# A two-layer transformer stack on eight cores: where the last cross attention's keys are made, how its queries are tiled, and how the last stages hand over

## The edit

- First attention: POOL scales turn t's probabilities right behind the rotated halves of turn t + 2, where it scaled those of t + 1 at the end; ScalarE writes a turn's normed rows one turn later, behind the copy of the probabilities.
- Quantised product: the class `Context` does there what `cross1` did with the keys (projection, softmax over n, transposes, product with ctx, contraction with Wv Wo), two sequences at a time, in 8 units, and leaves the result in DRAM. The "whole up" step of 9 of the 11 tiles goes from ScalarE (7) and VectorE (2) to POOL.
- `down0`, `attend1`, `cross1`, `swiglu`: rows stay in SBUF (`head.xa`, `head.xb`); `latents` is part of `attend1`, its input weights are loaded in `down0`, the cross attention's in `attend1`. Eleven pieces of weights are decoded ahead of `swiglu` and three inside it, where all 14 were decoded ahead.
- `cross1`: only queries, in 8 units of two sequences with 1024 entries per row; POOL scales them where VectorE did.

```diff
@@
                 for t in TURNS:
                     if real(t - 1):
                         keep_probs(t - 1)
+                    if real(t - 2):
+                        norm.normed_on_scalar(act, t - 2)
                     if split_piece(t) is not None:
                         blocks.keep(act, split_piece(t), place())
                     if real(t + 2):
@@
                         pairs(t + 2)
                     if real(t + 1):
                         exps(t + 1)
-                    if real(t - 1):
-                        norm.normed_on_scalar(act, t - 1)
                     if split_piece(t) is not None:
                         act.wait_ge(blocks.whole_kept, split_piece(t) + 1)
                         blocks.high(act, split_piece(t))
+                norm.normed_on_scalar(act, NT)
             @block.vector
             def _(dve):
...
                 for t in TURNS:
                     if real(t + 2):
                         rotated(t + 2)
+                    if real(t):
+                        normalised(t)
                     if prepared(t - 1) is not None:
                         blocks.scaled(pool, prepared(t - 1))
                     if split_piece(t - 1) is not None:
                         blocks.low(pool, split_piece(t - 1))
                     if real(t - 1):
                         norm.root_and_shift(pool, t - 1, m_half)
-                    if real(t + 1):
-                        normalised(t + 1)
                 pool.wait_ge(blocks.low_kept, len(block_turns))
...
+class Context:
...
+    def load(self, sp):
+        sp.dma_start(self.w2k, self.w["qk"][:, 1, :]).then_inc(self.loaded, 16)
+        for i in range(NTL):
+            sp.dma_start(self.ct[:, i, :], rows(self.ctx, i)).then_inc(self.loaded, 16)
+        sp.dma_start(self.wv, self.w["v"]).then_inc(self.loaded, 16)
+        sp.dma_start(self.wo, self.w["o"]).then_inc(self.loaded, 16)
+    def store(self, sp):
+        sp.wait_ge(self.m_ready, 2 * NTL)
+        sp.dma_start(self.m_out, self.m_flat).then_inc(self.m_stored, 16)
...
+    def keys(self, pe, u):
+        i, n = divmod(u, self.NB)
+        if u == 0:
+            pe.wait_ge(self.loaded, self.LOADED)
+        if u == 1:
+            pe.wait_ge(self.wvo_ready, 1)
+        if u >= 2:
+            pe.wait_ge(self.ek_ready, 2 * (u - 1))
+        for b in range(2):
+            at = slice(S * b, S * b + S)
+            mm = pe.matmul(self.bank(u, b), self.w2k[at, n * P:(n + 1) * P], self.ct[at, i, :], start=True, stop=True)
+        mm.then_inc(self.k_done, 1)
...
+    def turn_keys(self, pe, u):
+        if u == 0:
+            pe.wait_ge(self.ctT_ready, NTL)
+        pe.wait_ge(self.ek_ready, 2 * u + 2)
+        for b in range(2):
+            if u > 0:
+                pe.wait_ge(self.ekT_ready, 2 * (u - 1) + b + 1)
+            for t in range(self.NB):
+                mm = pe.transpose(self.ps_t[:, b, t * P:(t + 1) * P], self.eks[b][u % 2][:, t * P:(t + 1) * P], self.ident[:, :])
+            mm.then_inc(self.k_turned, 1)
+    def add_keys(self, pe, u):
+        i, n = divmod(u, self.NB)
+        pe.wait_ge(self.ekT_ready, 2 * u + 2)
+        if n == 0 and i > 0:
+            pe.wait_ge(self.sums_ready, i)
+        for t in range(self.NB):
+            for b in range(2):
+                to = slice(S * b, S * b + S)
+                mm = pe.matmul(self.ps_s[to, n * P:(n + 1) * P], self.ctT[:, i, t, to], self.ekT[b][:, t, n * P:(n + 1) * P],
+                               start=t == 0, stop=t == self.NB - 1, tile_position=(0, S * b))
+        mm.then_inc(self.added, 1)
...
+    def exp_keys(self, act, u):
+        i, n = divmod(u, self.NB)
+        act.wait_ge(self.kmx_ready, u + 1)
+        for b in range(2):
+            if u >= 2:
+                act.wait_ge(self.k_turned, 2 * (u - 2) + b + 1)
+            self.nc.scalar.activation(self.eks[b][u % 2], self.bank(u, b), ACT.Exp, bias=self.kmx[:, u, b:b + 1],
+                                      accum_out=self.ksm[:, i, b, n:n + 1]).then_inc(self.ek_ready, 1)
+    def keep_turned(self, act, u):
+        i, n = divmod(u, self.NB)
+        for b in range(2):
+            act.wait_ge(self.k_turned, 2 * u + b + 1)
+            self.nc.scalar.copy(self.ekT[b][:, :, n * P:(n + 1) * P], self.ps_t[:, b, :].rearrange("p (t d) -> p t d", t=self.NB)
+                                ).then_inc(self.ekT_ready, 1)
...
+    def key_max(self, dve, u):
+        dve.wait_ge(self.k_done, u + 1)
+        self.nc.vector.tensor_reduce(self.kmx[:, u, :], self.ps_k[:, 2 * (u % 2):2 * (u % 2) + 2, :], AX.X, ALU.max, negate=True
+                                     ).then_inc(self.kmx_ready, 1)
...
+            return it in (0, 1)
...
+                sp.wait_ge(gate_done, N)
+                context.load(sp)
...
+                pe.wait_ge(up_kept, N + 2)
+                context.keys(pe, 0)
                 sq.turn_ends(pe, ends_of(1), ident)
+                context.combine(pe)
+                context.turn_ctx(pe)
+                context.keys(pe, 1)
+                pe.wait_ge(sq.step, 3)
+                for u in range(Context.UNITS):
+                    context.turn_keys(pe, u)
+                    if u + 2 < Context.UNITS:
+                        context.keys(pe, u + 2)
+                    context.add_keys(pe, u)
+                    if u == 6:
+                        context.contract(pe, 0, 0)
+                        context.contract(pe, 0, 1)
+                context.contract(pe, 1, 0)
+                context.contract(pe, 1, 1)
                 oq.turn_ends(pe, ends_of(0), ident)
...
                 for it in range(IT):
                     count_whole_gate(it)
+                    if it == 0:
+                        context.keep_combined(act)
+                        context.keep_ctx(act)
+                    if it == 6:
+                        context.keep_sums(act, 0)
+                    if 0 <= it - 2 < Context.UNITS:
+                        context.keep_turned(act, it - 2)
+                    if 0 <= it - 1 < Context.UNITS:
+                        context.exp_keys(act, it - 1)
                     if it >= 2:
                         count_whole_up(it)
-                    if not on_vector(it):
-                        whole_up(it)
+                context.keep_sums(act, 1)
...
+                context.key_max(dve, 0)
                 for it in range(IT):
-                    if it + 1 < IT and it + 1 > 1 and on_vector(it + 1):
-                        whole_up(it + 1)
                     multiply(it)
+                    if it + 1 < Context.UNITS:
+                        context.key_max(dve, it + 1)
+                    if it == IT - 2:
+                        context.inverse(dve, 0)
+                        context.keep_contracted(dve, 0, 0)
+                        context.keep_contracted(dve, 0, 1)
+                    if it == IT - 1:
+                        context.inverse(dve, 1)
+                        context.keep_contracted(dve, 1, 0)
+                        context.keep_contracted(dve, 1, 1)
                     product_least(it)
...
+                    if not on_vector(it):
+                        pool.wait_ge(ui_counted, it + 1)
+                        nc.gpsimd.tensor_scalar(up_again(it % AHEAD)[0:r, :], u_count[0:r, n, :], uq.get(uq.MINUS_ZERO)[0:r], 1.0,
+                                                ALU.add, ALU.mult).then_inc(u_ready, 1)
...
             @block.sync
             def _(sp):
-                sp.dma_start(xres[:, :], rows(x_in, 0)).then_inc(xres_in, 16)
-                for i in range(0, NTL - 1):
-                    sp.wait_ge(norm.y_ready, i + 3)
-                    sp.dma_start(xres[:, :], rows(x_in, i + 1)).then_inc(xres_in, 16)
-                    norm.store(sp, x_out, i, i + 1)
-                norm.store(sp, x_out, NTL - 1, NTL)
-                norm.all_stored(sp, NTL)
+                sp.dma_start(xres[:, :, :], x_in[0:OWN, :].rearrange("(t p) n -> p t n", p=P)).then_inc(xres_in, 16)
+                sp.wait_ge(m_stored, 16)
+                head.load(sp)
             @block.tensor
             def _(pe):
...
+class Head:
...
+    def load(self, sp):
+        w = self.w
+        from_down = w["down"].rearrange("(c p) (e h l) -> p c e h l", p=P, e=2, h=NKV1)
+        to_down = self.wdn.rearrange("p c (h e l) -> p c e h l", e=2, h=NKV1)
+        for c in range(DC):
+            for e in range(2):
+                sp.dma_start(to_down[:, c, e, :, :], from_down[:, c, e, :, :]).then_inc(self.down_in, 16)
+        self.pieces.load(sp, 0)
+        self.pieces.load(sp, 1)
+        sp.dma_start(self.wku[:, :, :], w["k_up"].rearrange("(c p) n -> p c n", p=P)).then_inc(self.up_in, 16)
+        sp.dma_start(self.wvu[:, :, :], w["v_up"].rearrange("(c p) n -> p c n", p=P)).then_inc(self.up_in, 16)
+        sp.dma_start(self.causal[:, :], self.k["causal"]).then_inc(self.up_in, 16)
...
+        def move(copy, odd):
+            own = slice(64 * odd, 64 * odd + 64)
```

(217 more changed lines are left out.)

690 lines of the change are left out of this document (228 added, 462 removed).

## The computation

```
# layer 3, quantised product (q() takes minimum and maximum of the whole tensor)
up = q(xq @ wu.T); gate = q(xq @ wg.T); silu = q(gate * q(sigmoid(gate)))
o = q(silu * up);  y = o @ wd.T

# layer 5, linear cross attention, 8 heads; per sequence, c = 64 channels, n = 512
qh = softmax(Wq q, over the head's 64 entries) * 64 ** -0.5
kh = softmax(Wk k, over n)
context = kh @ vh.T              # depends on ctx and weights alone
out = Wo (context.T @ qh) + bo;  out = out / |out| * g * sqrt(64)
```

## The kernel as it stood

| | before |
|---|---|
| median of 3 (lowest to highest) | 1462.49 us (1461.82 to 1465.9) |
| the profiled execution, its span on the slowest core | 1466.87 us, 1465.0 us |
| cores, shortest to longest | 1441.5 to 1465.0 us |
| busy: TensorE, VectorE, ScalarE, POOL | 77%, 69%, 47%, 25% |

### Profiler output for the unedited kernel

One profiled execution on the slowest core, in us unless ns is written; L12 is line 12 of the kernel. 1 busy time (PEld: TensorE's weight loads), 2 busy tenths in 40 slices (PEclk: granted clock), 3 DMA queues, 4 the chain that ended last, 5 costly groups with the idle time before them and its releaser, 6 DMA issues. The chain is left out here.

```text
span 1465.0 us, 34159 instructions; the slowest of 8 cores (1441.5 to 1465.0 us)
## 1 busy us (share of the span) xinstructions
PE 1127.5 (77%) x14802; PEld 678.7 (46%) x14802; DVE 1004.5 (69%) x1555; ACT 694.0 (47%) x1042; POOL 365.0 (25%) x268
## 2 busy tenths in 40 slices
PE   2788998864789899986699999910439997599957
PEld 1555555542456666664344444400226665234345
DVE  3777777761488888765776489989335998578533
ACT  2445555541456666553222299888135443134311
POOL 0454444541132333332000032234000112101100
PEclk9877778986799999886799999955669998559779
DMA  4111111002212221100210022534083574311010
GB/s 125 51 38 44 45 45 51 17 15 57 65 45 66 66 67 47 40 18 24 79 36 8 0 99 100 169 114 136 29 239 131 178 200 120 108 32 38 15 37 15
DMA packets 50578, 102.89 MB, mean 70 GB/s; under 512 B 6812, under 2 KB 10364, under 8 KB 49052
## 3 DMA queue, kind: packets, MB, share of 16 engines
q1 hardware_dynamic: 50428, 100.70, 22.0%
HBM read 78.40 MB, written 22.28 MB: 69 GB/s over the span
## 5 line engine op out<-in xcount | busy, mean ns | idle before, releaser
L1552 PE MATMUL f0g_ps_w<-f0x_xqT,f0u_wgu 128*128 128x512 f16 (+1 forms) x1056 | 232.0, 380 | 5.3 <-ACT f0g_up L1598 4.0
L1552 PEld LDWEIGHTS f0g_ps_w<-f0x_xqT,f0u_wgu 128*128 128x128 f16 (+1 forms) x1056 | 105.6, 101 | 127.1 <-ACT f0g_up L1598 5.9
L1374 POOL TENSOR_TENSOR c_pr<-c_pr,c_rs 128x1024 f32<-128x1024 f32 x32 | 60.5, 1912 | 185.6 <-DVE c_rs L1308 185.6
L1235 ACT ACTIVATE c_pr<-c_dots 128x1024 f32<-128x1024 f32 x32 | 33.8, 1058 | 117.6 <-DVE c_dots L1298 117.6
L1804 POOL TENSOR_SCALAR f_inner<-f0g_gate_count,f0g_gate_par 128x512 f32<-128x512 uint16 (+1 forms) x44 | 33.9, 771 | 213.6 <-ACT f0g_gate_count L1588 213.6
L569 PE MATMUL a_ps_qkv<-a_w_all,a_xT 128*128 128x512 f16 (+1 forms) x384 | 74.2, 356 | 15.8 <-DVE a_xT L57 15.8
L1127 PE MATMUL c_ps_s<-c_kp,c_q 32*64 32x32 f32 x4096 | 75.8, 228 | 13.2 <-issue 13.2
L1127 PEld LDWEIGHTS c_ps_s<-c_kp,c_q 32*64 32x64 f32 x4096 | 70.9, 144 | 30.3 <-issue 30.3
L1294 DVE TENSOR_REDUCE c_mx<-c_ps_s 128x32 f32<-128x1024 f32 x32 | 39.2, 1224 | 53.3 <-PE c_ps_s L1127 53.3
L1577 ACT ACTIVATE f_inner<-f0g_ps_w 128x512 f32<-128x512 f32 (+1 forms) x44 | 26.3, 597 | 90.0 <-PE f0g_ps_w L1552 90.0
L863 POOL TENSOR_TENSOR a_pr<-a_pr,a_rs 128x2048 f32<-128x2048 f32 x16 | 58.0, 3623 | 42.4 <-DVE a_rs L804 42.4
(11 more groups left out here) (354 smaller groups left out, 2786.3 us busy)
## 6 DMA issues: line engine op xcount, KB each, us to landing
up_scratch<-f0g_up SPq DMA_DIRECT2D x40, 256.0 KB, 2.1
f0x_xqT<-up_scratch SPq DMA_DIRECT2D x10, 1024.0 KB, 5.4
a_stage<-in_latent_q SPq DMA_DIRECT2D x8, 1024.0 KB, 8.9
a_stage<-in_latent_o SPq DMA_DIRECT2D x8, 1024.0 KB, 9.0
c_xt<-x_after SPq DMA_DIRECT2D x18, 256.0 KB, 2.8
c_ct<-in_ctx SPq DMA_DIRECT2D x18, 256.0 KB, 3.1
x_after<-c_xn SPq DMA_DIRECT2D x18, 256.0 KB, 2.4
a_xt<-in_x SPq DMA_DIRECT2D x16, 256.0 KB, 4.1
```

Source lines behind the costliest of these rows:

```text
L1374: nc.gpsimd.tensor_tensor(part, part, per_row(rs, g).unsqueeze(2).broadcast_to([P, 2 * SLOTS, SPAN]), ALU.mult).then_inc(probs_ready, 1)
L1552: mm = pe.matmul(ps_w[0:r, bank, :], wgu[:, a, m, c, it * P:it * P + r], xqT[:, g, b, c, :], start=(c, a, b) == products[0], stop=(c, a, b ...
```

## Forecast, written ahead of the run

Bounds: TensorE in the cross attention, VectorE and ScalarE in the quantised product, the DRAM round trip between stages. Terms -55 - 22 - 10 - 5 + 18 - 6 + 2 = -78 gave 1385 us, range 1362 to 1415.

## Timing with the edit

The edit saved 7.2% of the run time.

| | before | after |
|---|---|---|
| median of the executions, us | 1462.15 (1459.69 to 1465.9) | 1361.58 (1356.98 to 1379.99) |
| ratio, 95% interval | | 0.9284 (0.9201 to 0.9367) |
| profiled execution, span of its slowest core, us | 1466.87, 1465.0 | 1357.99, 1355.9 |
| cores, shortest to longest, us | 1441.5 to 1465.0 | 1318.4 to 1355.9 |
| busy: TensorE, VectorE, ScalarE, POOL | 77%, 69%, 47%, 25% | 81%, 73%, 49%, 29% |

The ratio, which leaves out executions like the one of 1379.99 us, in which the cores of one die ran slower at a lower granted clock, puts the time at about 1357 us (1462.15 x 0.9284), 105 us less.

The account below looks back on a forecast made before the run.

Parts of the forecast that it names:

- Cross attention: Last cross attention: without the keys' work, 120 us become 65 with a start at the low clock, minus 55.
- Handovers: Stretches between stages: 46.2 us become about 24, 19.2 become 9, 18.0 become 13; minus 22, 10 and 5.
- Quantised product: Quantised product stage: taking in the keys, VectorE and ScalarE wait for TensorE at the low clock; 64 us become 82, plus 18.
- First attention: First attention: TensorE's 20.4 us of waits for copied probabilities shrink, part returning as lower clock or other waits; minus 6.
- Last layer: Last layer: takes 2 us more for three pieces.
- The rival named for a slower kernel: Product 64 to 120 us at TensorE's pace, cross attention saves nothing, weights late: about 1480 us; chance of slower 0.025.

## Looking back

### Why the prediction named the right direction and missed the size

Predicted were 1385 us, 1362 to 1415, as a sum of -78 us; measured were 1361.58 us by the median and 1357 us by the ratio of 0.9284 to before, about -105. The kernel ran just past the fast end of the range.

**The main cause of the outcome** is that the keys of the last cross attention moved from a stage that TensorE filled into one where it was idle. Before, TensorE was busy 115.9 of the 120.0 us of that stage; leaving the keys out of the kernel before, and nothing else, took the stage from 120.2 to 73.1 us (66.1 in the changed kernel). In the quantised product, where TensorE had been busy 2 us in all, the same keys cost 5.5 us (80.7 us without them, 86.2 with them) now that POOL does the whole-up step; with that step left on ScalarE and VectorE they cost 23.7 us (75.0 and 98.7). Both stages together gained 43 us (-54.1 and +11.2). Two other parts are as large as that: the three handovers, -44 us, which were read from the traces and not tried alone, and the two edits in the first attention, which give 32 us.

Step by step, as the prediction put it:

- *Cross attention, 120 us becoming 65, since TensorE and VectorE keep some 50 us each and TensorE starts at the low clock: minus 55.* The number held, 120.2 to 66.1 us, -54.1, partly by luck: TensorE kept 41.1 us and VectorE 60.6. VectorE is the busiest there, with the maxima, subtraction and sums of the queries and four pieces of decoding, and TensorE waits 21.9 us for POOL's scaling, which waits for VectorE's sums.
- *Handovers, minus 37 (46 to 24, 19 to 9, 18 to 13), with the risk of 5 MB of weights that land late.* -44.3 measured (45.8 to 16.5, 20.0 to 8.4, 17.9 to 14.5). The weights weren't late: the latents' product waited 0.89 us, for the copy of the transposed rows. The forecast kept the moves of the latents in the first handover; they took 12.8 us before, in 64 copies per engine, and 2.5 us after, in 8, beside the first queries. That loads, stores, block starts and these moves filled the stretches is read from the two traces; they weren't tried alone.
- *Quantised product, plus 18, because TensorE would pace the keys' units at the low clock.* +11.2 measured, for another reason. TensorE was busy 47.0 of 87.3 us at a granted clock of 0.68 and waited 14.8 us of the rest for ScalarE's copies; VectorE was busy 84.0 and paced the stage. The prediction took the whole-up step's move to POOL as free for VectorE and as 14 us off ScalarE. With the step back on ScalarE the stage took 98.7 us, so the move saves 12.5 us where the keys are, and without the keys the stage took 80.7 us against 75.0 before, so it costs 5.7 us where they are not.
- *First attention, minus 6.* **This is the step that failed**: -35.8 us measured. The wait was found in the right place (TensorE for the copied probabilities, behind ScalarE's wait for POOL's shift), and then priced at a third of 20.4 us, on the argument that other waits or a lower clock would take the rest. Undoing the two edits cost 32 us (310.3 to 342.6), undoing ScalarE's alone 32 us (341.9), undoing POOL's alone 7 us (317.7). The other 3.5 us are not the edits' but go with the lower granted clock of four cores in the trace of the kernel before (0.83 to 0.84, 349.5 to 350.8 us). Two things were mis-sized. The 20.4 us were read from 40 to 300 us on core 0; the stage goes on to 350 us, and over all of it the wait was 33.3 us there and 38.2 us on core 2. And little of it came back. On core 2 it fell to 4.6 us; TensorE's other idle time rose by 7.7 us, and its matmuls took 5.3 us less, as the granted clock rose from 0.91 to 0.93 where it was expected to fall: 31.2 us in all. VectorE and TensorE had been busy 230 and 247 us of 342, so neither was full.
- *Last layer, plus 2 for three pieces decoded inside it.* +3.3 measured, of which 2.7 before the norm; the chain that ended last now runs through the two decoding steps and the cast in it.

The terms that missed are the first attention (30 us more gain), the product (7 us less loss) and the handovers (7 us more gain), 44 us in all by the medians over cores. The slowest core gained 11 us less than the median core (-109 against -120), as attend1 took 134.8 to 160.7 us on different cores after the change and 142.4 to 149.9 before.

The rival named for a slower kernel (the keys hold the product at TensorE's pace for 120 us, the queries wait in a chain of five engines) did not come about: 86.2 and 66.1 us.

### What to carry to other kernels

Look for a stage in which the engine that is full elsewhere is idle, and move work there that depends on nothing in between; leaving the work out of the old stage tells what the move can give (47 us here) before it is written. What it costs in the new stage depends on what else the change moves there (5.5 or 23.7 us here), so try the two together and apart. Where an in-order engine waits for a late side result ahead of work that the bottleneck needs, put the side result behind it. Read such a wait over the whole stage (20.4 us in a window that ended early were 33.3), and then ask what the waiting engine meets next: the same 33.6 us of wait taken away gave 24 us on core 2 while POOL's old order stood behind it, and 30 with that changed too. An engine's order may be worth nothing until another's is mended (0.7 us alone, up to 7.4 behind it), so try such edits in a square of four.

### What the runs showed of the hardware

**POOL and VectorE take turns when VectorE multiplies two SBUF tensors.** In the kernel whose quantised product has no keys, core 0, timeline (start us, us):

```profile
940.59 2.04 POOL L1992 TENSOR_SCALAR f_inner<-f0u_xg,f0g_silu_par,f0g_both 128x2048 f32<-128x2048 uint16 x1
...
941.01 3.76 DVE L1946 CUSTOM_DVE_ANT_0 f_inner<-f0x_xqT,f_inner 128x2048 f32<-128x2048 f32 x1
942.62 3.99 POOL L1996 TENSOR_SCALAR f0x_xqT<-f0x_xqT,f0g_up_par 128x2048 f32<-128x2048 uint16 x1
...
944.81 2.29 DVE L1952 TENSOR_REDUCE f_prod_ends<-f_inner 128x1 f32<-128x2048 f32 x1
```

The product takes 2.3 us alone (mean 2.37 us with the whole-up step on ScalarE). Here it begins at 941.01, POOL's step ends at 942.63, and the product ends 2.14 us later; POOL's next step, 1.97 us where it meets no product, begins at 942.62 and ends 1.84 us after the product. The minimum, with one input, takes 2.29 us beside POOL as it does alone. So a tile is a cycle of 6.0 us, 2.04 + 3.99 on POOL and 3.76 + 2.29 on VectorE, which neither engine's work (4.0 and 4.6 us) explains. The Trainium skill, in "SBUF — State Buffer", section "Who interferes with whom", has a port pair that the two engines lock for a whole instruction, VectorE when it has two SBUF inputs; by that rule the trace agrees, with these durations.

With the keys in the stage VectorE takes its 1.21 us maximum, from PSUM, between product and minimum. POOL's step then fits beside the two, and takes 1.97 us, so most of the maximum costs nothing: the cycle is 6.27 us. By these rows that is why the keys cost 5.5 us and not the 13 us of VectorE's work on them. Timeline of the changed kernel, core 0:

```profile
947.59 1.21 DVE L1553 TENSOR_REDUCE f0u_wgu<-f0g_ps_w 128x2 f32<-128x1024 f32 x1
947.76 1.97 POOL L2032 TENSOR_SCALAR f0x_xqT<-f0x_xqT,f0g_up_par 128x2048 f32<-128x2048 uint16 x1 [2.24 <-ACT f0x_xqT L1847]
948.72 2.27 DVE L1977 TENSOR_REDUCE f_prod_ends<-f_inner 128x1 f32<-128x2048 f32 x1
...
950.92 3.02 DVE L1971 CUSTOM_DVE_ANT_0 f_inner<-f0x_xqT,f_inner 128x2048 f32<-128x2048 f32 x1
```

**attend1 took 134.8 us on one core and 156.4 us on another of the same die in one execution**, with the same instructions. The granted clock was 1.00 on core 2 (and on core 3) and 0.81 on core 0 (0.79 on core 1). Core 2:

```profile
1041.50:1176.30 134.80, 126.28 (x849) 87.75 (x847) 115.75 (x181) 69.07 (x89) 17.54 (x6) 1.00 0.55 169
```

Its 24 query matmuls take 2.78 us at 1.00 and 3.33 us on core 0. Before the change the stage had 0.92 to 0.97 on all cores. The first attention of the kernel before had the same split: 0.83 to 0.84 on cores 0, 1, 4 and 5, and 0.90 to 0.91 on the others. What lowers the clock on some cores and not on others wasn't tried; in the kernel with the whole-up step on ScalarE the stage ranged from 135.2 to 150.7 us, and in the one with the first attention's edits undone core 3 took 148.7 and core 6 135.4 us, so it isn't tied to a core. The Trainium skill, "TensorE: Matmul & The Clock Gate", section "Seeing it yourself", tells of a peak-current limiter at 13/16 of the full clock for a whole die; 0.81 is that level, but here only two of the die's four cores show it over the stage.
